# Recommendation tower: W1 x W0 cross products accumulated in PSUM, and the last chunk's dense layers in steps of 96 and 32 rows

## The diff under test

- **Cross products.** They are no longer copied and folded one by one. Six steps (four "near", one for each quarter of the fields, and two "far") each gather their sums in a pair of PSUM banks over eight fields, with the order of columns picked by the matmuls' access patterns. The 192 columns of a field and quarter become calls of 96, 48 and 48 columns, or 96, 48, 24 and 24; the far 128 columns become one call of 128, or two of 64. VectorE adds each finished step to the pair coefficients straight from PSUM, 20 additions in all. Two groups of columns of the pair products (SQUARE and NEXT) are interleaved for that.
- **Order at the start.** The factors of units 0 and 1, and the row transposes up to unit 2, stand between the cross products. ScalarE alone copies the factors of units 0 and 1, out of a single pair of banks. The copies of the transposed coefficients alternate between VectorE and ScalarE, over six banks in place of four.
- **Order at the end.** The last chunk's dense layers run as a step of 96 rows, put between the contractions of block 8, and a step of 32 rows after the last sum. The sum of block 6 and the second layer of the chunk before it go ahead of the last two groups of factors, and the sum of block 7 ahead of block 8's contractions.

```diff
...
-        C_BANKS = (TOP, ACC, TG, TG + 1)
+        C_BANKS = (TG + 2, TG + 3, ACC, TOP, TG, TG + 1)
...
 
         PAIR_BY = [int(x % 3 == 1 and x < 30) for x in range(M)]
-        CROSS_BY = [0] * M
-        W_BY = PAIR_BY + CROSS_BY
         V_GROUPS = -(-VCOLS // 4)
-        COPIER = [0] * V_GROUPS
-        FOLD_NEAR, FOLD_ALL = 10, 12
+        COPIER = [(n + 1) % 2 for n in range(V_GROUPS)]
+        NEAR_0, NEAR_1, FAR_0, NEAR_2, NEAR_3, FAR_1 = range(6)
+        CROSS_BANKS = ((TG + 2, TG + 3), (ACC, TOP))
...
-            return int(p == 1 and (group % 2 == 1 if 8 <= group < 4 * (ALL - 1) else group < 8 or group % 4 > 1))
+            return int(p == 1 and group >= 8 and (group % 2 == 1 if group < 4 * (ALL - 1) else group % 4 > 1))
 
         def copied(n, groups):
-            return sum(copier(i, p) == n if i // 4 >= NARROW else p == n == 0 for i in range(groups) for p in range(2))
+            return sum(copier(i, p) == n for i in range(groups) for p in range(2))
+
+        def t_bank(u, v):
+            return TG + (2 * (v % 2) if u > 1 else 0)
 
...
-                            last = pe.matmul(bank(TG + 2 * (v % 2) + r, 2 * n * COLS, 2 * COLS, 32 * (2 * i + k), M),
+                            last = pe.matmul(bank(t_bank(u, v) + r, 2 * n * COLS, 2 * COLS, 32 * (2 * i + k), M),
                                              xx[u % 2][D * r:D * (r + 1), x:x + M],
                                              p[D * r:D * (r + 1), y + 2 * k * COLS:y + 2 * (k + 1) * COLS],
...
             for n in range(2):
-                wait(pe, t_copied[n], copied(n, 4 * u + v - 1))
-            last = (narrow_group if u < NARROW else wide_group)(pe, u, v)
-            last.then_inc(t_done, 1)
+                wait(pe, t_copied[n], copied(n, 4 * u + v - (1 if u > 1 else 0)))
...
                 pairs(INNER + 4 * n, [[COLS, 2 * SUB], [2, 2], [1, 2]], [[QUART, 2 * SUB], [1, 2], [0, 2]], 4 * n,
                       [[QUART, 2 * SUB], [0, 2], [1, 2]], 4 * n + 2)
-            pairs(SQUARE, [[COLS, 2 * SUB], [1, QUART]], [[QUART, 2 * SUB], [1, QUART]], 0,
-                  [[QUART, 2 * SUB], [1, QUART]], 0)
-            pairs(NEXT, [[COLS, 2 * SUB], [1, 4]], [[QUART, 2 * SUB], [2, 4]], 0, [[QUART, 2 * SUB], [2, 4]], 1)
+            pairs(SQUARE, [[COLS, 2 * SUB], [3, 4], [2, 2]], [[QUART, 2 * SUB], [2, 4], [1, 2]], 0,
+                  [[QUART, 2 * SUB], [2, 4], [1, 2]], 0)
+            pairs(NEXT, [[COLS, 2 * SUB], [3, 4]], [[QUART, 2 * SUB], [2, 4]], 0, [[QUART, 2 * SUB], [2, 4]], 1)
             for e in range(2):
...
-        def cross_product(pe, x):
-
-            if x == 0:
+        def pairs_copied(eng, x):
+
+            for n in range(2):
+                wait(eng, u_copied[n], PAIR_BY[:max(x, 0)].count(n))
+
+        def cross_bank(pe, step):
+
+            if step < 2:
+                pairs_copied(pe, M)
+            wait(pe, folded, step - 1)
+            return CROSS_BANKS[step % 2]
+
+        def near_product(pe, step, q, h):
+
+            outer, rest = CROSS_BANKS[step % 2]
+            w = w1_sb[:, (q * QUART + h) * O:(q * QUART + h + 1) * O]
+
+            def product(n, col, y, count, stride):
+                return pe.matmul(at(psum, n * BANK + col * WIDE_Z, [[stride * WIDE_Z, count], [1, WIDE_Z]]), w,
+                                 at(t_sb, w0x_at + (q * QUART + y) * WIDE_Z, [[1, count * WIDE_Z]]),
+                                 start=(h == 0 and (n == outer or col == 0)), stop=(h == QUART - 1 and (n == outer or col == NEAR - INNER - 1)))
+
+            i, m = h % 4, h // 4
+            if m == 0:
+                product(outer, 4 * i, 4, 4, 1)
+            else:
+                product(outer, i, 0, 4, 4)
+            if i < 2:
+                product(rest, 4 * m + 2 * i, 4 * m + 2, 2, 1)
+            else:
+                product(rest, 4 * m + i - 2, 4 * m, 2, 2)
+            n = 8 + 3 * (h // 2)
+            if h % 2 == 0:
+                return product(rest, n, h, 2, 1)
+            product(rest, n + 1, h - 1, 1, 1)
+            return product(rest, n + 2, h, 1, 1)
+
+        def near_products(pe, step, q, first=0, end=QUART):
+
+            if first == 0:
+                cross_bank(pe, step)
+            if step == NEAR_0 and first == 0:
                 pe.wait_ge(w0_ready, 2)
-            w_bank_free(pe, M + x)
-            q = x // QUART
-            n, w = (M + x) % len(W_BANKS), w1_sb[:, x * O:(x + 1) * O]
-            pe.matmul(bank(W_BANKS[n], 0, QUART * WIDE_Z), w,
-                      at(t_sb, w0x_at + q * QUART * WIDE_Z, [[1, QUART * WIDE_Z]]), start=True, stop=True)
-            pe.matmul(bank(W_BANKS[n], QUART * WIDE_Z, QUART * HALF), w,
-                      at(t_sb, w0x_at + (q ^ 1) * QUART * WIDE_Z + Z_HALF[q ^ 1], [[WIDE_Z, QUART], [1, HALF]]),
-                      start=True, stop=True).then_inc(u_done, 1)
+            for h in range(first, end):
+                last = near_product(pe, step, q, h)
+            if end == QUART:
+                last.then_inc(cross_done, 1)
+
+        def far_products(pe, step, k, part):
+
+            banks = CROSS_BANKS[step % 2] if part else cross_bank(pe, step)
+            q = 2 * k + 1 - part
+            y0 = w0x_at + q * QUART * WIDE_Z + Z_HALF[q]
+            for h in range(QUART):
+                x = HALF * k + QUART * part + h
+                w = w1_sb[:, x * O:(x + 1) * O]
+                if part == 0:
+                    last = pe.matmul(bank(banks[h // 4], h % 4 * 128, 128), w, at(t_sb, y0, [[WIDE_Z, QUART], [1, HALF]]),
+                                     start=(h % 4 == 0), stop=False)
+                else:
+                    for n in range(2):
+                        last = pe.matmul(at(psum, banks[n] * BANK + h * HALF, [[128, 4], [1, HALF]]), w,
+                                         at(t_sb, y0 + 4 * n * WIDE_Z, [[WIDE_Z, 4], [1, HALF]]),
+                                         start=False, stop=(h == QUART - 1))
+            if part == 1:
+                last.then_inc(cross_done, 1)
 
...
-        def copy_cross(eng, copy, x):
-            eng.wait_ge(u_done, M + x + 1)
-            copy(cross[:, x * XS:(x + 1) * XS],
-                 bank(W_BANKS[(M + x) % len(W_BANKS)], 0, XS)).then_inc(u_copied[CROSS_BY[x]], 1)
-
-
-
-        def add_cross(dve, col, block, field, dims, x, src, src_dims):
-
-            dst = coef_t_at + col * 128 + M * block + field
-            return dve.tensor_tensor(at(t_sb, dst, dims), at(t_sb, dst, dims),
-                                     at(cross, x * XS + src, src_dims), ALU.add)
+        def add_cross(dve, col, count, block, field, src, step, n):
+
+            dims = [[128, count], [1, n]]
+            out = at(t_sb, coef_t_at + col * 128 + M * block + field, dims)
+            return dve.tensor_tensor(out, out, at(psum, src, [[step, count], [1, n]]), ALU.add)
...
-        def fold_near(dve, q, second):
-
-            YS, block, x = WIDE_Z, 2 * (q % 2) + q // 2, q * QUART
+        def fold_near(dve, step, q):
+
+            dve.wait_ge(cross_done, step + 1)
+            outer, rest = CROSS_BANKS[step % 2]
+            block = 2 * (q % 2) + q // 2
             for z, f, n in near_parts(q):
-                def add(col, dims, x_n, y_n, strides):
-                    return add_cross(dve, col, block, f, [[128 * d, c] for d, c in dims] + [[1, n]],
-                                     x + x_n, y_n * YS + z, [[d, c] for d, (_, c) in zip(strides, dims)] + [[1, n]])
-
-                add(OUTER, [(4, 4), (1, 4)], *((4, 0, (YS, XS)) if second else (0, 4, (XS, YS))))
-                for m in (0, 4):
-                    add(INNER + m, [(2, 2), (1, 2)], *((m + 2, m, (YS, XS)) if second else (m, m + 2, (XS, YS))))
-                last = add(NEXT, [(1, 4)], *((1, 0) if second else (0, 1)), (2 * XS + 2 * YS,))
-                if not second:
-                    last = add(SQUARE, [(1, QUART)], 0, 0, (XS + YS,))
-            last.then_inc(fold_step, 1)
-
-        def fold_far(dve, k, second):
-
+                add_cross(dve, OUTER, 16, block, f, outer * BANK + z, WIDE_Z, n)
+                last = add_cross(dve, INNER, NEAR - INNER, block, f, rest * BANK + z, WIDE_Z, n)
+            last.then_inc(folded, 1)
+
+        def fold_far(dve, step, k):
+
+            dve.wait_ge(cross_done, step + 1)
             for e in range(2):
                 for half in range(2):
-                    block, a = 2 * e + (k ^ half), QUART // 2 * e + 2 * half
-                    if second:
-                        x, src, dims = HALF * k + QUART, a * HALF, [[HALF, 2], [XS, QUART], [1, HALF]]
-                    else:
-                        x, src, dims = HALF * k + a, 0, [[XS, 2], [HALF, QUART], [1, HALF]]
-                    last = add_cross(dve, NEAR + 1, block, HALF * (1 - k), [[QUART * 128, 2], [128, QUART], [1, HALF]],
-                                     x, QUART * WIDE_Z + src, dims)
-            last.then_inc(fold_step, 1)
-
-        def copied_w(dve, x):
-
```

(236 more changed lines are left out.)

10 lines of the change are left out of this document (1 added, 9 removed).

## The program it belongs to

```python
def _cin_layer(X, prev_x, W, b):
    x_i = jnp.einsum('bmd,bhd->bmhd', X, prev_x).reshape(bsz, m * h, d)
    return jnp.einsum('oc,bcd->bod', W, x_i) + b[None, :, None]
...
e = jnp.stack([tbl_0[ids[:, 0]], ..., tbl_31[ids[:, 31]]], axis=1)   # 512 x 32 x 64
prev_x, cin_outs = e, []
for W, b in ((W0, b0), (W1, b1)):
    x_i = _cin_layer(e, prev_x, W, b)
    cin_outs.append(x_i.sum(axis=2))
    prev_x = x_i
z = jnp.concatenate(cin_outs, axis=1)
h = jnp.concatenate([z, dense_ctx], axis=1)                          # 512 x (256 + 16)
h = jnp.maximum(h @ W_top1 + b_top1, 0.0)                            # 512
h = jnp.maximum(h @ W_top2 + b_top2, 0.0)                            # 256
y = h @ W_top3
```

## Where the time went without the edit

| What | us |
|---|---|
| device time, median of 3 | 200.55 |
| the profiled execution: its time; its span on the core | 200.88; 198.7 |
| busy in the span: TensorE (PE); weight loads (PEld); VectorE (DVE); ScalarE (ACT) | 182.7; 158.1; 144.9; 145.5 |
| cross products on PE: first starts; last ends (timeline) | 18.15; 36.69 |
| last copy of a pair product by ScalarE ends (timeline) | 19.82 |
| folding on DVE, busy, 70 instructions (costliest groups) | 16.3 |
| coefficient transposes on PE: first starts; last ends (timeline) | 43.11; 49.34 |
| last of the last block's contractions on PE ends (timeline) | 190.22 |
| the output's DMA is issued (timeline) | 197.13 |

### One profiled run, no edit

How to read it: one execution, slowest core, us unless ns; L and a number is a source line. 1 busy time by engine, 2 the same in 40 slices (tenths; PEclk the granted TensorE clock), 3 DMA queues, 4 the chain that set the end, 5 groups by cost and what they waited for, 6 DMA issues and landing times.

```text
span 198.7 us, 8905 instructions
## 1 busy us (share of the span) xinstructions
PE 182.7 (92%) x3815; PEld 158.1 (80%) x3815; DVE 144.9 (73%) x385; ACT 145.5 (73%) x366; POOL 124.1 (62%) x134
## 2 busy tenths in 40 slices
PE   6999999869569869999999999999999999997985
PEld 6999999758457637867888877788888879896984
DVE  2247979996499999699995778999874797673100
ACT  2488888649738987699787779979677788774423
POOL 3777778777777777777777777777777772000000
PEclk9999999999999996999999999999999999999999
DMA  5991111111133334526311511141141114010100
GB/s 163 325 329 36 26 30 20 23 34 27 30 62 50 79 79 81 102 69 158 62 30 30 79 30 30 33 80 32 29 80 31 28 30 73 0 33 4 28 3 0
DMA packets 16520, 12.26 MB, mean 62 GB/s; under 512 B 12513, under 2 KB 12897, under 8 KB 16482
## 3 DMA queue, kind: packets, MB, share of 16 engines
q1 hardware_dynamic: 12242, 7.44, 14.5%
q0 software_dynamic: 4096, 4.20, 12.3%
q10 hardware_dynamic: 144, 0.07, 0.1%
HBM read 9.59 MB, written 0.00 MB: 48 GB/s over the span
## 4 chain that ended last, share of the span: by engine, by line
PE 67%; ACT 17%; DVE 6%; issue 6%; DMA 2%; SPq 1%; POOL 0%; ACTq 0%; POOLq 0%
PE psum L448 20%; PE psum L217 12%; ACT t_sb L258 9%; PE psum L315 6%; PE psum L326 5%; PE psum L535 4%; PE psum L517 4%; DVE prod L285 4%; PE psum L328 4%; ACT coef L717 3%; PE psum L187 3%; DVE t_sb L254 2%; PE psum L626 2%; PE psum L202 2%; PE psum L506 2%
## 5 line engine op out<-in xcount | busy, mean ns | idle before, releaser
L616 POOL DMA_INDIRECT rows<-table,idx x128 | 123.4, 964 | 40.8 <-issue 38.1
L285 DVE TENSOR_TENSOR prod<-psum,xx 128x512 f32<-128x512 f32 (+2 forms) x224 | 89.6, 472 | 15.8 <-issue 7.8
L258 ACT ACTIVATE t_sb<-psum 64x308 f32<-64x308 f32 (+1 forms) x180 | 76.6, 425 | 21.4 <-PE psum L217 14.8
L448 PE MATMUL psum<-coef,t_sb 128*64 128x128 f32 (+1 forms) x954 | 54.1, 275 | 1.2 <-DMA t_sb<-t_sb 1.2
L448 PEld LDWEIGHTS psum<-coef,t_sb 128*64 128x64 f32 (+1 forms) x954 | 47.6, 131 | 4.9 <-issue 3.4
L217 PE MATMUL psum<-prod,xx 64*32 64x154 f32 x1920 | 42.3, 297 | 6.7 <-DVE prod L285 2.3
L217 PEld LDWEIGHTS psum<-prod,xx 64*32 64x32 f32 x1920 | 30.1, 106 | 14.2 <-issue 9.7
L254 DVE COPY t_sb<-psum 64x308 f32<-64x308 f32 x64 | 30.8, 481 | 7.9 <-PE psum L217 6.6
L717 ACT ACTIVATE coef<-psum 128x320 f32<-128x320 f32 (+2 forms) x46 | 19.9, 488 | 2.5 <-PE psum L328 0.6
L347 DVE TENSOR_TENSOR t_sb<-t_sb,coef 128x64 f32<-128x64 f32 (+6 forms) x70 | 16.3, 303 | 1.6 <-ACT coef L717 1.4
L268 ACT ACTIVATE xx<-psum 128x256 f32<-128x256 f32 x32 | 12.4, 388 | 4.5 <-PE psum L187 4.0
(11 more groups left out here) (38 smaller groups left out, 122.8 us busy)
## 6 DMA issues: line engine op xcount, KB each, us to landing
rows<-table,idx POOLq DMA_INDIRECT x128
t_sb<-t_sb SPq DMA_DIRECT2D x28, 64.0 KB, 3.0
w_sb<-w1t SPq DMA_DIRECT2D x3, 512.0 KB, 7.5
t_sb<-w0x SPq DMA_DIRECT2D x1, 768.0 KB
w0g_sb<-w0g SPq DMA_DIRECT2D x1, 512.0 KB
w_sb<-top SPq DMA_DIRECT2D x2, 256.0 KB
w_sb<-top SPq DMA_DIRECT2D x1, 512.0 KB
w_sb<-w1t SPq DMA_DIRECT2D x1, 384.0 KB, 5.1
```

What stands on the lines that cost most here:

```text
L258: copy_t(act, lambda o, i: act.activation(o, i, ACT.Copy), 0, u, v)
L285: return dve.tensor_tensor(at(p, col, out), at(psum, XT[g] * BANK + a, first), at(x, x0 + b, second), ALU.mult)
L448: return pe.matmul(bank(ACC, half * O, O, j, width), t_sb[:, c:c + width], w, start=i < places, stop=i >= n - places, tile_position=(0, j))
L616: pool.indirect_dma_start(rows[:, c:c + D], None, table[:, :], bass.IndirectOffsetOnAxis(ap=idx[:, g:g + 1], axis=0))\
```

## A guess before measuring

The prediction took TensorE, filled with short calls at the start and already full at the end, to bound the kernel. It summed 200.55 + 11.5 - 1.5 + 4, less some overlap, to 213 us, range 203 to 219.

## On the chip

The kernel now needs 9.3% more time.

The changed kernel takes 219.83 us (median of ten runs, 218.23 to 232.12) against 200.54 us before: a ratio of 1.0926, 95% interval 1.0872 to 1.098. In some runs of this kernel, and of the one with the new start alone further down, TensorE's granted clock is at half through much of the start (here the runs of 230 to 232 us); the ratios, and the times compared from here on, leave these out, and without them the changed kernel takes 219.0 us (six runs, 218.23 to 220.22).

What follows compares the result with a forecast made beforehand.

Steps and rivals of the forecast that it cites:

- A short call costs as much as one of 128 columns: Cross products: 0.11 us a pass however few the columns, so 160 calls x 2 passes take 35.2 us.
- The work taken from ScalarE and VectorE was not TensorE's time and gives little back: Start: 32 ScalarE copies of about 0.5 us and roughly half of 16.3 us folding go, none of it PE's time.
- The first contraction 11.5 us later, at about 68 us: Start: cross products, factor groups and transposes on PE move the contraction from 56.4 to about 68 us.
- 1 to 2 us returned by an emptier VectorE and a steadier clock: After the start: may return 1 to 2 us, entered in the sum as 1.5 us off.
- The end 4 us longer: End: 22 calls of the 96-row step add 4.8 us, shorter ScalarE operations return about 1: 4 us more.
- Less some overlap: Whole sum: an unsized deduction after the other terms, leading to 213 us.
- The rival: Short calls cost by columns: cross products keep 17 us, contraction near 50 us, time 197 us; faster by over 1%: 0.14.

Runs made afterwards that it cites:

- the head alone: Every part of the change but the dense steps and the end's order, on the kernel before: 213.67 us against 199.85, ratio 1.0688.
- the tail alone: Only the 96- and 32-row steps, their dense layers and the new order at the end, on the kernel before: 207.73 us, ratio 1.0396.

## Looking back

### Why the kernel became slower, and where the prediction fell short

The main cause: the change cuts the cross products' columns into 160 matmul calls of 24 to 128 columns where there were 64 of 192 and 128, and each of a call's two passes loads 128x128 weights, 0.114 us, which the few columns behind it can't hide. The 320 loads take 36.5 us of TensorE, where the 64 calls took 17.6. With the same columns in 96 calls and everything else of the change kept (so that the sums are no longer those of the reference), the time was 205.09 us in place of 219.0 at the full clock, and the first contraction came as early as in the old kernel (55.96 against 56.38 us); with short calls alone put into the old kernel it rose from 199.85 to 217.58 us. The rest, about 6 us, is the end: a dense step of 96 rows was added to a TensorE that was already full, and the step of 32 rows that stayed behind the last sum takes hardly less (5.99 us from that sum to the output) than the 128 rows did (6.39).

Weight loads: the Trainium skill, page "TensorE: Matmul & The Clock Gate", section "LDWEIGHTS (loading the stationary operand)", says that a weight load takes about its number of columns divided by 1.2, in ns, whatever the rows; for 128 columns that makes 107 ns, an estimate. The trace agrees: the loads come 0.112 to 0.116 us apart. The Trainium skill's page "TensorEngine Tiling (Array Packing)", section "Instruction Overhead", gives a short matmul an overhead of about 60 cycles; at 2.4 GHz that would be 25 ns, an estimate. Here, with float32 weights loaded anew for each pass, passes of 24, 48 and 96 columns all came 0.11 us apart. In the same trace passes of 96 columns came 0.083 us apart where the weights were a single column wide (the third dense layer), so the wide weight load is the floor that counts.

Point by point:

- **A short call costs as much as one of 128 columns** (forecast from z sums of 32 and 64 columns that took the same 0.44 us): right. Forecast 35.2 us for the cross products, measured 36.5, since a pass took 0.114 us on average and not 0.11.
- **The work taken from ScalarE and VectorE was not TensorE's time and gives little back**: right. VectorE's folding fell from 16.3 to 7.6 us and then waited 22.1 us for TensorE.
- **The first contraction 11.5 us later, at about 68 us**: right in mechanism, 1.9 us too small. It came at 69.78, 13.4 us later. 1.3 of that is the price of a pass; the rest is spread over the factor groups, the transposes and the last copies.
- **1 to 2 us returned by an emptier VectorE and a steadier clock**: 0.9 us came back between the first contraction and block 7's last one (124.6 in place of 125.5 us); from what, was not tested. The clock was no steadier: each of the two traced executions has one slice at 0.6, near 77 us before and near 89 us after.
- **The end 4 us longer** (4.8 for the 22 calls of the 96-row step, less 1 for shorter ScalarE operations): mis-sized; it is 5.7. The step's first two layers alone (20 calls) took 2.85 + 1.95 = 4.8. What the sum put at nothing are two waits that the new order makes: 0.64 us, in which the contraction of the last block waits for factor copies, now that their factors stand behind a z sum and a dense layer, and 0.34 us, in which the 96-row second layer waits for its ReLU. And the shorter ScalarE operations gave back 0.4 us, not 1: the way from the last z sum to the output's DMA went from 6.39 to 5.99 us.
- **"Less some overlap"**: a term without a reason. The terms as forecast made 214.5 us, and 1.5 were taken off for an overlap that no row showed. The traces show none: from the end of block 7's contraction to that of the last one the changed end takes 14.5 us with the new start and 14.5 without it (8.4 before), and the head's loss, the middle's small gain and the end's loss make up the whole (13.4 - 0.9 + 5.7 us, against 18.3 for the span). The times alone can't settle 1.5 us: the head alone costs 13.8 us, the tail alone 7.9 (1.4 of it, in the execution with a trace, from a clock that fell in its last layers), the whole change 18.4, and the intervals of the first two are 2 us and more to either side.

Thus the direction and the main cause were right, and what failed are the sizes in the sum: 213 us, range 203 to 219, against 219.83 over all runs and 219.0 at the full clock, the upper end of that range. The head's term came out 1.9 us too small, the time to be returned 0.6 us too large, the end's term 1.7 us too small for the two waits left out and the ScalarE time that did not come back, and the overlap took off another 1.5 us for nothing. Together, but for rounding, these are the 5.8 us from 213 to the 218.8 of the traced execution.

The rival (short calls cost by their columns, 197 us) is refuted by both kernels that changed the number of calls and kept the columns: 205.09 us with the change in 96 calls, 217.58 us with the old kernel in 160.

### What to carry to other kernels

Before columns are regrouped so that another engine has less to add or copy, count the matmul calls, not the columns: with float32 and 128x128 weights a pass of 24 to 96 columns cost here what one of 128 does, 0.11 us, so that five calls where two did the same doubled the stage. Work taken from VectorE and ScalarE is worth something only where TensorE waits for them: in this head it had waited, before the change, some 5 of the 19 us between 37 and 56 us, and 19 us of new TensorE work swamped that. Splitting the last layers by rows hardly shortened what follows the last sum (6.39 to 5.99 us), as their time is weight loads; it added the loads once more.

### What the runs showed of the hardware that was not expected

TensorE's granted clock can fall to half while the engine is shown busy without a gap. With the tail alone changed, it was full from 196 to 198 us, where TensorE was busy throughout with passes of 32 columns behind 128x128 weights, and at half from 200 us on, in the second layer's passes of the same kind: 16 of them took 3.40 us where the whole change's took 1.96.

```profile
212.57 1.96 PE L546 MATMUL psum<-hid,w_sb 128*128 128x32 f32 x16
```

The level of 0.50 is 1.2 of 2.4 GHz. The whole change, with the same 32-column steps at its end, also loses the clock, later (0.85 between 213 and 215 us); the kernel before, whose last layers work on 128 columns, keeps it at 1.00 from 190 us to its end. What triggers the fall was not tested. The Trainium skill's page "TensorE: Matmul & The Clock Gate", section "HAM oscillation — how this bites in real kernels", tells of falls after TensorE has stood idle. In the 8 us before the fall here TensorE waited only twice, 0.33 us for a ReLU and 0.22 us for a copy; this case doesn't fit that account.
